# A two-layer attention and FFN kernel: the last two attention tiles written out, FFN pieces and transposes put among them, GpSimd normalising four tiles

### What does this kernel compute?

```python
x = x + tanh(g_xattn[0]) * L0_xattn(layernorm(x), ctx, Wq, Wk, Wv, Wo, q_norm_w, k_norm_w)
x = x + tanh(g_ffn[0])   * L0_ffn(layernorm(x), w_gate, w_up, w_down)
x = x + tanh(g_xattn[1]) * L1_xattn(ctx, ctx, layernorm(x))
x = x + tanh(g_ffn[1])   * L1_ffn(layernorm(x), ...)   # router, 16 experts, shared expert

# L0_xattn, per batch of 128 tokens, 32 heads of 128, 8 key/value heads, keys from [ctx, x]:
probs = softmax(rms_norm(q) @ rms_norm(k).T / sqrt(128));  y = (probs @ v) @ Wo
# L0_ffn: inner width 1376
gate, up = xf @ w_gate.T, xf @ w_up.T;  inter = silu(gate) * up
inter_q = trunc(clip(inter * 128, -128, 127));  out = trunc(clip(inter_q @ w_down.T * 128, -128, 127))
```

### What was edited?

Tiles 6 and 7 of the last group leave the common loop (which now breaks off at tile 6) and are written out on each engine in a new order. On TensorE, projection of tile 4, weighing of tile 5 and the first two `turn_x` now stand between the scores of tile 6 and those of tile 7, and half 0 of the first FFN chunk stands ahead of the chunk loop in pieces, with `turn_x(5)`, `(6)` and `(7)` among them. GpSimd, which only formed the roots before, now also normalises the rows of tiles 0 to 3; its constants for routing (`routing_maps`) move behind that work. ScalarE splits the first FFN weights earlier, and VectorE keeps the row normalisation of tiles 4 to 7.

```diff
 # GpSimd
+            def first_half_rows(t):
+                pool.wait_ge(ln_rstd_ready[0], NB + t + 1)
+                if t >= 2:
+                    pool.wait_ge(ln_transposed[0], NB + t - 1)
+                pool.tensor_scalar(first_rows[:, t % 2, :], x_sb[:, t, :], ln_mv[0][:, t, 0:1], ln_rstd[0][:, t, :],
+                                   ALU.subtract, ALU.mult).then_inc(ln_row_ready[0], 1)
+
+            for t in range(2):
+                ln_root(NB + t)
+                first_half_rows(t)
+            ln_root(NB + 2)
+            gu_low(0, 0, P)
+            first_half_rows(2)
+            ln_root(NB + 3)
+            first_half_rows(3)
             routing_maps()
-            for t in range(5):
-                ln_root(NB + t)
-            gu_low(0, 0, P)
-            for t in range(5, NB):
+            for t in range(4, NB):
                 ln_root(NB + t)
             wd_low(0, 0, P)
 # ScalarE: in the loop, after pt_high(n - 1)
+                    if b == NB - 2 and last_group(g):
+                        break
...
-                    if b >= 6 and last_group(g):
-                        xt_high(2 * (b - 6))
-                        xt_high(2 * (b - 6) + 1)
-                    if b == 7 and last_group(g):
-                        gu_high(0, 0, P)
...
             groups(act, one_group)
-            pt_high(G * NB - 1)
+            last = G * NB - 1
+            exps(last - 1, NB - 2)
+            gu_high(0, 0, P)
+            xt_high(0)
+            o_high(last - 2, 1)
+            pt_high(last - 1)
+            xt_high(1)
+            exps(last, NB - 1)
+            o_high(last - 1, 0)
+            pt_high(last)
+            xt_high(2)
+            o_high(last, 1)
+            xt_high(3)
             xt_high(4)
-            o_high(G * NB - 1, 1)
-            xt_high(5)
...
-            xt_high(6)
             act.wait_ge(y_added, G * NB)
             wd_high(0, 0, P)
+            xt_high(5)
+            xt_high(6)
             xt_high(7)
 # VectorE: the loop breaks off at tile 6, and loses its ln_rows_of and xt_low calls
             def add_last_y(t):
-
                 add_y(last - (NB - 1) + t, t)
+
+            def last_stats(t):
                 dve.wait_ge(y_added, last + 1 - (NB - 1) + t)
                 ln_stats_of(NB + t, t)
 
+            def last_rows(t):
+                if t == 4:
+                    dve.wait_ge(ln_row_ready[0], NB + 4)
+                ln_rows_of(NB + t, t)
+
+            add_last_y(3)
+            maxima(last - 1)
+            pt_low(last - 2)
+            dve.wait_ge(q_rstd_ready, PAIRS * G)
+            bias_of(last - 1, NB - 2)
+            last_stats(3)
+            add_last_y(4)
+            normalise(last - 1)
+            maxima(last)
+            o_low(last - 2, 1)
+            bias_of(last, NB - 1)
+            pt_low(last - 1)
+            last_stats(4)
+            xt_low(0)
+            normalise(last)
             add_last_y(5)
+            o_low(last - 1, 0)
+            last_stats(5)
             pt_low(last)
-            xt_low(4)
-            ln_rows_of(NB + 5, 5)
+            last_rows(4)
+            xt_low(1)
+            xt_low(2)
             add_last_y(6)
             o_low(last, 1)
+            xt_low(3)
+            last_stats(6)
+            xt_low(4)
+            last_rows(5)
+            add_last_y(7)
+            last_stats(7)
+            last_rows(6)
             xt_low(5)
-            ln_rows_of(NB + 6, 6)
-            add_last_y(7)
+            last_rows(7)
             xt_low(6)
-            ln_rows_of(NB + 7, 7)
             xt_low(7)
 # TensorE: the loop breaks off after the scores of tile 6, and loses its turn_x calls
+            def inner_part_of(c, j, width, half, i, first, end):
+                tok = slice(half * D, half * D + D)
+                for k in range(first, end):
+                    mm = three(pe, bank[2 * half + i][0:width, :], gu_hi[:, j, i, k, 0:width],
+                               gu_lo[:, j, i, k, 0:width], xt_hi[:, k, tok], xt_lo[:, k, tok],
+                               k == 0, k == KC - 1)
+                if end == KC:
+                    mm.then_inc(gu_done, 1)
...
             def inner_chunk(c, j, width, following):
-                pe.wait_ge(gu_lo_ready, c + 1)
-                inner_half(c, j, width, 0)
-                if isinstance(c, int) and c == 0:
-                    turn_x(7)
+                if after_first(c):
+                    pe.wait_ge(gu_lo_ready, c + 1)
+                    inner_half(c, j, width, 0)
+                else:
                     pe.wait_ge(ln_lo_ready[0], 2 * NB)
                 inner_half(c, j, width, 1)
 
-
-            turn_probs(G * NB - 1)
-            turn_x(4)
+            last = G * NB - 1
+            project_out(G - 1, NB - 4)
+            weigh_values(G - 1, NB - 3)
+            turn_x(0)
+            turn_x(1)
+            scores(G - 1, NB - 1, 0)
+            scores(G - 1, NB - 1, 1)
+            turn_probs(last - 1)
+            project_out(G - 1, NB - 3)
+            weigh_values(G - 1, NB - 2)
+            turn_x(2)
+            turn_probs(last)
             project_out(G - 1, NB - 2)
             weigh_values(G - 1, NB - 1)
-            turn_x(5)
+            turn_x(3)
+            turn_x(4)
             project_out(G - 1, NB - 1)
+            pe.wait_ge(gu_lo_ready, 1)
+            pe.wait_ge(exp_done, 4 * G * NB)
+            pe.wait_ge(ln_lo_ready[0], NB + NB // 2)
+            inner_part_of(0, 0, P, 0, 0, 0, 1)
+            turn_x(5)
+            inner_part_of(0, 0, P, 0, 0, 1, KC)
             turn_x(6)
+            inner_part_of(0, 0, P, 0, 1, 0, 1)
+            turn_x(7)
+            inner_part_of(0, 0, P, 0, 1, 1, KC)
```

More of the change, by code:

```diff
@@ L1196, in one_group @@
                         ln_stats_of(NB + b - 3, b - 3)
[L1197 to L1208, removed]
             groups(dve, one_group)
@@ L1697, in one_group @@
                         (kv_half, q_half)[b % 2](ng, np_, 0)
[L1698 to L1702, removed]
                     if after_start(g, b, 1):
@@ L1707, in one_group @@
                     back = (g, b - 2) if b >= 2 else (g - 1, b + NB - 2)
-                    early = b >= 6 and last_group(g)
-                    if after_start(g, b, 2) and not early:
+                    if after_start(g, b, 2):
                         project_out(*back, range(0, 2))
@@ L1719, in inner_half @@
                     pe.wait_ge(inter_ready[half], c)
-                tok = slice(half * D, half * D + D)
                 for i in range(2):
[L1722 to L1726, removed]
+                    inner_part_of(c, j, width, half, i, 0, KC)
             def inner_chunk(c, j, width, following):
-                pe.wait_ge(gu_lo_ready, c + 1)
-                inner_half(c, j, width, 0)
-                if isinstance(c, int) and c == 0:
-                    turn_x(7)
+                if after_first(c):
+                    pe.wait_ge(gu_lo_ready, c + 1)
+                    inner_half(c, j, width, 0)
+                else:
                     pe.wait_ge(ln_lo_ready[0], 2 * NB)
                 inner_half(c, j, width, 1)
-            turn_probs(G * NB - 1)
-            turn_x(4)
+            last = G * NB - 1
[10 more added lines that the diff above has]
+            turn_probs(last)
             project_out(G - 1, NB - 2)
             weigh_values(G - 1, NB - 1)
+            turn_x(3)
+            turn_x(4)
+            project_out(G - 1, NB - 1)
+            pe.wait_ge(gu_lo_ready, 1)
+            pe.wait_ge(exp_done, 4 * G * NB)
+            pe.wait_ge(ln_lo_ready[0], NB + NB // 2)
+            inner_part_of(0, 0, P, 0, 0, 0, 1)
             turn_x(5)
-            project_out(G - 1, NB - 1)
+            inner_part_of(0, 0, P, 0, 0, 1, KC)
             turn_x(6)
+            inner_part_of(0, 0, P, 0, 1, 0, 1)
+            turn_x(7)
+            inner_part_of(0, 0, P, 0, 1, 1, KC)
             chunks(pe, inner_chunk)
```

### Where does the old version spend its time?

The page is one execution under the profiler, slowest core; times in us unless marked ns, Lnnn a source line. Parts: engine busy times, 40 slices in busy tenths (PEclk is TensorE's granted clock), DMA queues, the critical chain, the costliest instruction groups (busy, mean ns, idle before and its releaser), DMA issues.

```text
span 1282.2 us, 20367 instructions
## 1 busy us (share of the span) xinstructions
PE 1199.4 (94%) x6791; PEld 1018.2 (79%) x6791; DVE 818.2 (64%) x2400; ACT 575.7 (45%) x1349; POOL 358.4 (28%) x307
## 2 busy tenths in 40 slices
PE   7899999999999999999999999969999888789992
PEld 6788898888988898889888888847877665567771
DVE  6667667667676766676767666766878688531113
ACT  4545555455445554545545545433443323233340
POOL 5413023122121321312302312123333133165551
PEclk8999999999999999999999999989999998899996
DMA  7001001000000100101100000011223227233425
GB/s 262 1 34 50 1 34 50 1 33 16 33 33 0 49 10 23 49 0 33 49 0 33 0 1 1 25 27 53 74 74 94 74 74 265 104 99 127 132 79 197
DMA packets 37447, 73.51 MB, mean 57 GB/s; under 512 B 6098, under 2 KB 22482, under 8 KB 35349
## 3 DMA queue, kind: packets, MB, share of 16 engines
q1 hardware_dynamic: 30708, 56.33, 13.0%
q0 software_dynamic: 4960, 12.33, 3.1%
q10 hardware_dynamic: 1728, 4.20, 0.9%
HBM read 64.45 MB, written 12.32 MB: 60 GB/s over the span
## 4 chain that ended last, share of the span: by engine, by line
PE 54%; DVE 24%; issue 10%; ACT 6%; POOL 4%; DMA 1%; SPq 1%; DVEq 0%; ACTq 0%; POOLq 0%
PE bank L335 13%; PE bank L337 12%; PE bank L336 12%; PE bank L1873 4%; ACT probs L773 3%; DVE iq L1258 3%; DVE probs L1116 2%; PE bank L1621 2%; PE bank L1891 2%; DVE k_junk L1073 2%; PE bank L1757 2%; DVE row_max L1089 2%; DVE pt_lo L1103 1%; POOL k_rstd L556 1%; PE bank L1563 1%
## 5 line engine op out<-in xcount | busy, mean ns | idle before, releaser
L773 ACT ACTIVATE probs<-bank,exp_bias,q_rstd 128x256 f32<-128x256 f32 x256 | 141.2, 562 | 144.8 <-DVE exp_bias L1097 144.8
L1108 DVE TENSOR_TENSOR o_lo<-bank,o_hi 128x512 fp32r<-128x512 f32 x64 | 44.3, 692 | 185.8 <-ACT o_hi L766 185.7
L335 PE MATMUL bank<-wkv_hi,kv_src_lo 128*128 128x256 f32 x512 | 146.3, 286 | 1.7 <-DVE kv_src_lo L1141 1.7
L337 PE MATMUL bank<-wkv_hi,kv_src_hi 128*128 128x256 f32 x512 | 146.1, 285 | 0.0
L336 PE MATMUL bank<-wkv_lo,kv_src_hi 128*128 128x256 f32 x512 | 146.0, 285 | 0.0
L560 POOL TENSOR_TENSOR q_rstd<-q_var,minus_half 128x8 f32<-128x8 f32 x32 | 52.4, 1637 | 302.8 <-DVE q_var L1076 302.8
L762 ACT ACTIVATE pt_hi<-bank 128x512 fp32r<-128x512 f32 x128 | 69.5, 596 | 115.8 <-PE bank L1621 115.8
L335 PE MATMUL bank<-wo_hi,o_lo 128*128 128x512 f32 x256 | 105.4, 412 | 1.0 <-DVE o_lo L1108 1.0
L335 PE MATMUL bank<-wq_hi,kv_src_lo 128*128 128x512 f32 x256 | 103.2, 403 | 0.8 <-POOL wq_lo L545 0.8
L337 PE MATMUL bank<-wo_hi,o_hi 128*128 128x512 f32 x256 | 102.8, 402 | 0.0
L336 PE MATMUL bank<-wo_lo,o_hi 128*128 128x512 f32 x256 | 102.1, 399 | 0.0
(11 more groups left out here) (261 smaller groups left out, 3116.3 us busy)
## 6 DMA issues: line engine op xcount, KB each, us to landing
weights<-r_w SPq DMA_DIRECT2D x16, 768.0 KB, 8.9
wq_raw<-wq SPq DMA_DIRECT2D x8, 1024.0 KB, 4.8
wo_raw<-wo SPq DMA_DIRECT2D x8, 1024.0 KB, 4.8
wkv_raw<-wkv SPq DMA_DIRECT2D x8, 512.0 KB, 3.4
gu_raw<-w_gate SPq DMA_DIRECT2D x10, 256.0 KB, 3.3
gu_raw<-w_up SPq DMA_DIRECT2D x10, 256.0 KB, 3.5
wd_raw<-w_down SPq DMA_DIRECT2D x10, 256.0 KB, 3.8
x_sb<-x SPq DMA_DIRECT2D x4, 512.0 KB, 9.7
```

The source lines that it names most:

```text
L335: eng.matmul(out_ap, a_lo, b_hi, start=start, stop=False)
L337: return eng.matmul(out_ap, a_hi, b_hi, start=False, stop=stop)
L773: act.activation(probs[:, h, :], scores_ps[h // 2][:, (h % 2) * 256:(h % 2) * 256 + 256], ACT.Exp, bias=exp_bias[:, h:h + 1], scale=q_rstd ...
L1108: dve.tensor_tensor(o_lo[:, par, :], o_ps[:, :], o_hi[:, par, :].bitcast(F32), ALU.subtract)\
```

### What were the times without the change?

| what | before |
|---|---|
| median of 3 runs (lowest to highest) | 1288.28 us (1287.07 to 1289.25) |
| the profiled execution's own time | 1284.16 us |
| its span in the profile | 1282.2 us |
| TensorE busy | 1199.4 us (94%) |
| VectorE busy | 818.2 us (64%) |
| ScalarE busy | 575.7 us (45%) |
| GpSimd busy | 358.4 us (28%) |
| mean granted TensorE clock | 0.976 |

### What happened to the run time?

The edit saved 1.3% of the run time.

| | before | after |
|---|---|---|
| median | 1287.67 us (1285.1 to 1289.25, 4 runs) | 1270.78 us (1268.44 to 1274.25, 4 runs) |
| ratio after / before | | 0.9873, 95% interval 0.9845 to 0.9901 |
| profiled execution, its span | 1284.16 us, 1282.2 us | 1270.98 us, 1269.2 us |
| mean granted clock | 0.976 | 0.982 |

The ratio makes 16.4 us of 1287.67 us (0.0127 x 1287.67), with an interval of 12.7 to 20.0 us.

A forecast was written before the change was run, and what follows sets the result against it. TensorE was taken to bound the kernel except at the seam between attention and FFN, where it waits; 5.5 us on rows, 4 on probabilities, 1.5 on low parts and 1.5 of clock make 12.5 us, likeliest 1276 us, range 1271 to 1283.

The forecast's parts named there:

- At most some 16.6 us can come back: Seam where attention ends and FFN begins: ceiling on the gain, 14.2 us of TensorE idle time plus about 2.4 of clock.
- 5.5 of the 6.4 us on rows: Seam: of TensorE's 6.4 us standing still for normalised rows of x, about 5.5 us come back.
- 4 of the 5.4 on probabilities: Seam: of TensorE's 5.4 us standing still for normalised softmax probabilities, 4 us come back.
- 1.5 of the 2.4 on low parts: Seam: of TensorE's waits on the last low part (1.4 us) and an attention output's low part (1.0), 1.5 come back.
- 1.5 us of clock loss: Seam, after TensorE's waits: of about 2.4 us lost to a lower granted clock, 1.5 us come back.
- It removes the wait on rows because GpSimd forms them without standing behind its constants or in VectorE's queue: Seam, first tiles: GpSimd's rows, with earlier projection of tile 4 and weighing of tile 5, remove TensorE's wait on rows.
- Projection and weighing cover the softmax chains: Seam: projection of tile 4 and weighing of 5 cover tile 6's chain; projection of 5, weighing of 6, a transpose tile 7's.
- The FFN pieces cover the rows of tiles 5 to 7: Seam, start of the FFN: its pieces on TensorE cover the rows and splits of tiles 5 to 7.
- The way to the other side, GpSimd holding VectorE back: Seam: GpSimd's new rows stretch both softmax normalisations and several rows by 2 us each, about 1290 us; slower had 0.07.

### Why was the prediction right, and where its parts were not?

The main cause is the new order of work on TensorE, VectorE and ScalarE at the seam. With that order alone, the rows back on VectorE and GpSimd's constants back ahead of the roots, the kernel took 1270.38 us beside 1284.7 us of the kernel before in the same series; the whole change took 1270.78 us beside 1287.67 us. In the traces TensorE's seam was 34.0 us long with the order alone, 33.9 with the whole change and 48.7 before. The forecast was 1276 us in a range of 1271 to 1283, "faster" at 0.86; the median of 1270.78 lies 0.2 us beyond the fast end of the range. The gain was 16.4 us (12.7 to 20.0) where 12.5 had been forecast.

- *"At most some 16.6 us can come back"* (14.2 us of TensorE idle time and 2.4 us of lost clock): the idle time was right, the clock was not. Idle time fell from 14.2 to 3.3 us, and the clock gave back 3.5 us, more than the 2.4 that the ceiling had for it; together that is 14.4 of the 14.8 us by which the seam is shorter in the trace. With 3.3 us of idle time still there, the ceiling was too low. TensorE is dense behind the seam, and the rest of the span from there took 400.3 us before and 399.7 after, so the gain reached the end; the spans differ by 13.0 us because the execution of the kernel after began its seam 2.4 us later.
- *5.5 of the 6.4 us on rows*: 6.2 came back (0.2 left). *4 of the 5.4 on probabilities*: 3.9 (1.5 left). *1.5 of the 2.4 on low parts*: 0.8, since the 1.4 us on the FFN's input went and the wait ahead of the projection rose from 1.0 to 1.6. These three terms together: 11.0 forecast, 10.9 measured.
- *1.5 us of clock loss*: this term was too small, and it makes most of the difference between the 12.5 us forecast and the 14.8 us by which the seam is shorter. The granted clock was 1.00 all through the seam of the profiled execution. Before, it had been at half in parts of 838 to 844 us and of 862 to 868, and busy time there times the missing share is 3.5 us, all of which came back; the forecast had read 2.4 from the means of two wide stretches and so missed a third. That all of it came back is in part luck: with the rows on VectorE and the same order, the profiled execution lost 1.7 us to the clock. What is left between 14.8 and 16.4 us is within the spread of the runs, of which four of after range over 5.8 us.
- *"It removes the wait on rows because GpSimd forms them without standing behind its constants or in VectorE's queue"*: wrong as a reason. With GpSimd's rows and the constants behind them, but the old order, the kernel took 1287.77 us beside 1286.8 (no gain), and TensorE waited 8.3 us on rows in place of 6.4: a row tile takes 2.1 us on GpSimd and 0.54 on VectorE. With the new order and the rows on VectorE it took 1270.52 us. The second reason of the same sentence, that projection of tile 4 and weighing of tile 5 come earlier, was the right one: they stand ahead of the transposes and give the rows time, whoever forms them.
- *Projection and weighing cover the softmax chains*: right, but half the story. In the kernel before, the exponentials of tile 6 were ready at 843.79 us and VectorE normalised them at 846.41, because its queue had the low part of tile 5's output first, and that waited for TensorE. Moving the constants alone gave 4.9 us (1281.87 us beside 1286.8) and left the 5.4 us on probabilities as they were; only the order took them down, to 1.5.
- *The FFN pieces cover the rows of tiles 5 to 7*: right. With that half in one piece behind the transposes the kernel took 1274.34 us; TensorE waited 3.4 us on rows in place of 0.2, and lost 3.0 us to the clock behind these waits.
- *The way to the other side, GpSimd holding VectorE back*: it is real, but small. VectorE's normalisation of tile 6 took 3.29 us in place of 1.14, under GpSimd's weight split rather than under its new rows, and TensorE waited 1.5 us for it. With the split started later (and the rows on VectorE) the normalisation took 1.14 us again and TensorE waited 0.6 us, so the stretch cost about 1 us; but a bias of four elements a partition behind it took 1.43 us in place of 0.15, and the kernel came to 1269.51 us against 1270.52 without that edit, which is not clear of the spread. No VectorE instruction took longer than usual while GpSimd formed rows, but no normalisation began at such a time either; what such a meeting would cost is not shown.

The Trainium skill's page "SBUF — State Buffer" (section "Who interferes with whom") says that VectorE and GpSimd share a pair of SBUF ports which one instruction holds to its end, and that it touches VectorE's instructions in a two-port mode and those with two SBUF inputs. The trace agrees where GpSimd ran its weight split: the normalisation was held (3.29 us; that it ran in such a mode is not shown), and so was the bias, which reads two SBUF tensors (1.43 us, ending as GpSimd's 2.39 us did). It does not agree where GpSimd formed rows: in the kernel after the same bias took its usual 0.15 us in the middle of such an instruction, and so it did (0.14 to 0.15 us) in the other four meetings of this kind in the traces.

```profile
845.60 2.12 POOL L625 TENSOR_SCALAR first_rows<-x_sb,ln_mv,ln_rstd 128x512 f32<-128x512 f32 x1
...
847.48 0.15 DVE L1117 SCALAR_TENSOR_TENSOR exp_bias<-row_max,q_rstd 128x4 f32<-128x4 f32 x1
```

### What carries over to other kernels?

Where in-order engines wait on each other in turn, sum the idle time of the bounding engine over the stretch, and read the clock in short stretches: 14.2 us idle and 3.5 us of clock were what could come back here, and an order that starts each chain early and puts ready work behind it brought back three quarters of the idle time. Look in each engine's queue for an instruction that is ready but stands behind one that waits for the engine you want to feed. Gains of single repairs do not add: moving the constants was worth 4.9 us alone and nothing that the runs show once the order had made their lateness harmless (1270.38 us with them ahead of the roots, 1270.52 with them behind).

### What was not expected of the hardware?

The granted clock did not follow the length of a stop alone. Two kernels with the new order and VectorE's rows, which differ only in where GpSimd's constants stand, had the same stop of 1.57 us ahead of the transposes of tile 6's probabilities. With the constants behind, the clock fell afterwards (two stretches of 2 us, busy times of the five engines, then the clock):

```profile
846.00:848.00 2.00, 2.00 (x5) 1.61 (x6) 1.94 (x4) 2.00 (x8) 0.93 (x3) 0.51 0.00 0
848.00:850.00 2.00, 2.00 (x7) 1.52 (x7) 1.96 (x7) 0.60 (x3) 0.72 (x1) 0.64 0.00 0
```

With the constants ahead, the stretches at the same place (1.1 us earlier in its span) show none of it:

```profile
845.00:847.00 2.00, 2.00 (x9) 1.64 (x10) 1.93 (x5) 2.00 (x8) 0.00 (x0) 1.00 0.00 0
847.00:849.00 2.00, 2.00 (x10) 1.58 (x10) 1.97 (x7) 0.51 (x2) 0.80 (x1) 1.00 0.00 0
```

The fall is to half, that is from 2.4 to 1.2 GHz, and costs 1.7 us in those two stretches (2.00 x 0.49 + 2.00 x 0.36). In the kernel before, a stop of 2.67 us left the clock at 1.00 and one of 2.95 us was followed by 0.50. Why the clock fell in the one and not in the other stays open. So one profile does not settle the clock term of a seam with stops; here two that stopped alike lie 1.7 us apart.

A row normalisation of 128x512 with two per-partition scalars takes 2.1 us on GpSimd, longer than its subtraction of two tensors of the same size (1.29 us).
